# An embedding-interaction tower: the MLP of a step moved one step later and spread among the picks, first ids loaded up front

## The edit

The MLP of unit s-2, not s-1, stands in step s, its items one by one among the picks and turns (a pair of those after each). Each step now ends with the products of both its tiles. The MLP of the last unit but one stands behind the last products, ahead of the last unit's. The ids of the first step's picks 4 to 9 get places of their own (in `x1` and `hid2`, not yet used) and are asked for at the start; the weights of the second and third layer are loaded after the last pick of the first step. The last unit's split inputs lie in the space of table 0. VectorE makes all ten one-hots of a step, then the weighing of unit s-2, then the split of unit s-1. At the end, half of the last tile's writes to the scratch and one of its reads go through GpSimd's queue.

```diff
 def step_order(s):
     t = TILES * s
-    picks = [("pick", s, n) for n in range(NP)]
+    picks = woven([("pick", s, n) for n in range(NP)], turns(t), 2)
     if s == 0:
-        return picks[:2] + woven(picks[2:], turns(t) + turns(t + 1)[:1], 1) + prods_of(t) + turns(t + 1)[1:]
-    out = prods_of(t - 1) + woven(picks[:5], turns(t)[:3], 2)
-    out += woven(layers(s - 1), turns(t)[3:], 3) + picks[5:7] + [("y", s - 1, 0)] + woven(picks[7:], turns(t + 1)[:2], 1)
-    out += woven(prods_of(t), turns(t + 1)[2:], 2)
+        return picks + prods_of(t) + turns(t + 1) + prods_of(t + 1)
+    if s > 1:
+        picks = picks[:2] + woven(picks[2:], layers(s - 2), 2)
+    y = [("y", s - 2, 0)] if s > 1 else []
+    out = picks + prods_of(t)[:2] + y + prods_of(t)[2:] + turns(t + 1) + prods_of(t + 1)
     if s == STEPS - 1:
-        out += prods_of(t + 1) + [("last", c, 0) for c in range(KC1)] + layers(s)[NC1:] + [("y", s, 0)]
+        out += layers(s - 1) + [("last", 0, 0), ("y", s - 1, 0)]
+        out += [("last", c, 0) for c in range(1, KC1)] + layers(s)[NC1:] + [("y", s, 0)]
     return out
...
+        x1_half_last = [halves[:, 0, KC1 * h:KC1 * h + KC1, :, :].rearrange("p c h d -> p c (h d)")
+                        for h in range(HALVES)]
...
+        first_pids = [(x1[:, n, :] if n < KC1 else hid2[:, n - KC1, :]).bitcast(i32) for n in range(len(FIRST_PIDS))]
...
+        def pids_of(g):
+            if g in FIRST_PIDS:
+                return first_pids[g - PIDS_RING], first_pids_loaded[g - PIDS_RING], 16
+            use = g if g < PIDS_RING else g - len(FIRST_PIDS)
+            return pids[:, use % PIDS_RING, :], pids_loaded[use % PIDS_RING], 16 * (use // PIDS_RING + 1)
...
+            pool.wait_ge(pairs_loaded, LAST_UNIT * (16 * PAIR_LOADS))
             pool.wait_ge(x1_split, LAST_UNIT)
-            for t in range(UNIT_TILES):
-                tile = LAST_UNIT * UNIT_TILES + t
-                wait_written(pool, tile)
-                read_scratch(pool, tile, 1, last_pairs_loaded[t][1])
+            pool.wait_ge(prods_free, ALL_TILES * USES)
+            write_scratch(pool, ALL_TILES - 1, range(2, QUADS), last_written_pool)
+            wait_written(pool, ALL_TILES - 1)
+            read_scratch(pool, ALL_TILES - 1, 1, last_pairs_loaded[UNIT_TILES - 1][1])
...
             for g in range(PIDS_RING):
                 load_pids(g)
             high_half(0)
-            load_weights()
+            for g in FIRST_PIDS[:3]:
+                load_pids(g)
             high_half(1)
+            for g in FIRST_PIDS[3:]:
+                load_pids(g)
...
                         if item[0] == "pick" and s == 0 and item[2] + 2 < NP:
                             high_half(item[2] + 2)
+                        if item == ("pick", 0, NP - 1):
+                            load_weights()
...
-                for n in range(5):
+                for n in range(NP):
                     make_onehots(s, n)
+                if s > 1:
+                    weigh(s - 2)
                 split_unit(s - 1)
-                make_onehots(s, 5)
-                make_onehots(s, 6)
-                weigh(s - 1)
-                for n in range(7, NP):
-                    make_onehots(s, n)
 
             dve.wait_ge(bottom_loaded, UNITS * 16)
+            dve.wait_ge(shared_full, PLACE["pick", STEPS - 1, 0] + 1)
             split_x1([0], None, LAST_UNIT)
             for c in range(CHUNKS):
                 dve.wait_ge(last_pairs_loaded[0][c], 16 * READS_PER_CHUNK)
             split_x1(range(1, KC1), slice(0, 1), LAST_UNIT + 1)
+            weigh(LAST_UNIT - 1)
```

More of the change, by code:

```diff
@@ L49 @@
 PIDS_RING = 4
+FIRST_PIDS = range(PIDS_RING, NP)
 ONEHOT_RING = 10
@@ L193, in build @@
         pids_loaded = [sem(f"pids_loaded{n}") for n in range(PIDS_RING)]
+        first_pids_loaded = [sem(f"first_pids_loaded{n}") for n in FIRST_PIDS]
         table_loaded = [sem(f"table_loaded{n}") for n in range(STAGES)]
@@ L222, in build @@
         scratch_written = sem("scratch_written")
-        last_scratch_written = sem("last_scratch_written")
+        last_written_sp = sem("last_written_sp")
+        last_written_pool = sem("last_written_pool")
         last_h1_full = sem("last_h1_full")
@@ L241, in wait_written @@
             else:
-                queue.wait_ge(last_scratch_written, 16 * QUADS)
+                queue.wait_ge(last_written_sp, 16 * 2)
+                queue.wait_ge(last_written_pool, 16 * 2)
         def read_scratch(queue, tile, c, loaded):
@@ L325, in _ @@
                     else:
-                        write_scratch(sp, tile, range(2), last_scratch_written)
+                        write_scratch(sp, tile, range(2), last_written_sp)
                     if t == 0:
@@ L329, in _ @@
                             sp.wait_ge(x1_split, unit)
+                        else:
+                            sp.wait_ge(onehot_ready, NP * PICK_CHUNKS)
                         sp.dma_start(x1[:, 0, :], bottom_t[unit, :, :]).then_inc(bottom_loaded, 16)
@@ L335, in _ @@
                     else:
[L336 to L340, removed]
+                        for c in range(CHUNKS):
+                            if c != 1 or tile < ALL_TILES - 1:
+                                read_scratch(sp, tile, c, last_pairs_loaded[t][c])
+                if unit > 1:
+                    store_y(unit - 2)
+            store_y(LAST_UNIT - 1)
             store_y(LAST_UNIT)
@@ L347, in load_pids @@
                 s, n = divmod(g, NP)
-                act.dma_start(pids[:, g % PIDS_RING, :], pick_ids[s, n, :].partition_broadcast(128)
-                              ).then_inc(pids_loaded[g % PIDS_RING], 16)
+                place, loaded, _ = pids_of(g)
+                act.dma_start(place, pick_ids[s, n, :].partition_broadcast(128)).then_inc(loaded, 16)
             def load_weights():
@@ L371, in copy_shared @@
                     nc.scalar.copy(dst, bank[:, 0:STEP].rearrange("d (g x) -> d x g", g=QUADS)).then_inc(shared_free, 1)
-                    if s * NP + n + PIDS_RING < STEPS * NP:
+                    if NP <= s * NP + n + PIDS_RING < STEPS * NP:
                         load_pids(s * NP + n + PIDS_RING)
@@ L404, in copy_products @@
                                ).then_inc(prods_free, 1)
[L405 to L411, removed]
             def copy_last_h1():
@@ L469, in split_x1 @@
             def split_x1(chunks, cols, splits):
-                parts = [[x[0:DIM if c == 0 else PAIRS_PER_CHUNK, c, :] for x in (x1, x1_half[0], x1_half[1])]
+                to = x1_half if splits < LAST_UNIT else x1_half_last
+                parts = [[x[0:DIM if c == 0 else PAIRS_PER_CHUNK, c, :] for x in (x1, to[0], to[1])]
                          for c in chunks]
@@ L508, in make_onehots @@
                 g = s * NP + n
-                dve.wait_ge(pids_loaded[g % PIDS_RING], 16 * (g // PIDS_RING + 1))
+                ids, loaded, value = pids_of(g)
+                dve.wait_ge(loaded, value)
                 for c in range(PICK_CHUNKS):
@@ L519, in make_onehots @@
                     nc.vector.tensor_scalar(onehot[0:PICK_PART, w % ONEHOT_RING, :],
-                                            pids[0:PICK_PART, g % PIDS_RING, :],
+                                            ids[0:PICK_PART, :],
                                             row_id[0:PICK_PART, c:c + 1], None, ALU.is_equal).then_inc(onehot_ready, 1)
@@ L570, in pick, with layer1_chunk @@
                 return last
-            def layer1_chunk(n, c, dst):
+            def layer1_chunk(n, c, dst, x=x1_half):
                 used = slice(0, DIM if c == 0 else PAIRS_PER_CHUNK)
                 for wh, xh in PASSES:
-                    last = nc.tensor.matmul(dst, w1_half[wh][used, c, 128 * n:128 * n + 128], x1_half[xh][used, c, :],
+                    last = nc.tensor.matmul(dst, w1_half[wh][used, c, 128 * n:128 * n + 128], x[xh][used, c, :],
                                             start=(c == 0 and (wh, xh) == PASSES[0]),
@@ L587, in last_layer1 @@
                 for n in range(NC1):
-                    last = layer1_chunk(n, c, last_h1[n])
+                    last = layer1_chunk(n, c, last_h1[n], x1_half_last)
                     if c == KC1 - 1:
```

## What the kernel has to compute

```python
e = jnp.stack([tbl_0[ids[:, 0]], ..., tbl_26[ids[:, 26]]], axis=1)     # 2048 x 27 x 128
interactions = jnp.einsum('bfd,bgd->bfg', e, e)
x = interactions.reshape(B, 27 * 27)[:, TRIL_IDX]                      # 351 pairs
h = jnp.concatenate([r_bottom_mlp_out, x, r_bottom_mlp_out], axis=1)   # 128 + 351 + 128
h = jnp.maximum(h @ W_top1 + b_top1, 0.0)                              # 607 -> 512
h = jnp.maximum(h @ W_top2 + b_top2, 0.0)                              # 512 -> 256
y = h @ W_top3                                                         # 256 -> 1
```

## Where the time went without the edit

| | |
|---|---|
| time, median of 3 (lowest to highest) | 484.88 us (480.78 to 485.67) |
| profiled execution: time, span | 485.0 us, 483.2 us |
| TensorE matmul busy | 392.0 us (81%) |
| VectorE busy | 234.2 us (48%) |
| ScalarE busy | 161.1 us (33%) |
| GpSimd busy | 288.7 us (60%) |
| mean granted TensorE clock | 0.94 |

### Its profile

The page is one execution under the profiler, slowest core; times in us unless marked ns, Lnnn a source line. Parts: engine busy times, 40 slices in busy tenths (PEclk is TensorE's granted clock), DMA queues, the critical chain, the costliest instruction groups (busy, mean ns, idle before and its releaser), DMA issues.

```text
span 483.2 us, 8173 instructions
## 1 busy us (share of the span) xinstructions
PE 392.0 (81%) x3104; PEld 373.7 (77%) x3104; DVE 234.2 (48%) x747; ACT 161.1 (33%) x291; POOL 288.7 (60%) x283
## 2 busy tenths in 40 slices
PE   0819888698949999699968989599995999699937
PEld 0818788698948889689867989588896898688836
DVE  3929757464460907445263816518074543716020
ACT  2414353224412353134422343123531244222512
POOL 4777777776763777567774677647774687500020
PEclk9978999899988999799997999889997999989988
DMA  8993446233540236322461236402361214500120
GB/s 194 270 266 88 113 137 149 62 80 73 142 114 23 67 92 144 76 54 63 115 153 29 68 74 152 96 24 78 98 154 46 66 57 128 128 1 11 43 64 0
DMA packets 49909, 45.80 MB, mean 95 GB/s; under 512 B 29969, under 2 KB 41907, under 8 KB 49870
## 3 DMA queue, kind: packets, MB, share of 16 engines
q0 software_dynamic: 8832, 17.96, 15.4%
q1 hardware_dynamic: 27992, 16.05, 12.9%
q10 hardware_dynamic: 13046, 11.27, 10.2%
HBM read 39.27 MB, written 5.98 MB: 94 GB/s over the span
## 4 chain that ended last, share of the span: by engine, by line
PE 51%; DMA 23%; SPq 11%; DVE 7%; issue 4%; ACT 3%; ACTq 0%; DVEq 0%
PE shared L564 16%; PE prods L647 13%; PE shared L576 11%; DMA scratch<-products 11%; DMA x<-scratch 7%; PE shared L598 6%; SPq L251 6%; SPq L235 5%; DMA pids<-in_pick_ids 4%; PE turned L631 3%; DVE onehot L519 2%; ACT products L402 2%; DVE halves L448 2%; DVE x_half L476 1%; DMA products<-in_tbl 1%
## 5 line engine op out<-in xcount | busy, mean ns | idle before, releaser
L275 POOL DMA_INDIRECT rows<-in_tbl,gids x272 | 285.1, 1048 | 132.8 <-issue 76.2
L519 DVE TENSOR_SCALAR onehot<-pids,row_id 125x256 fp32r<-125x256 int32 x640 | 191.1, 373 | 174.4 <-PE shared L564 146.3
L564 PE MATMUL shared<-onehot,halves 125*128 125x256 f32 x1280 | 174.7, 292 | 25.5 <-DVE onehot L519 14.4
L564 PEld LDWEIGHTS shared<-onehot,halves 125*128 125x128 f32 x1280 | 162.1, 196 | 32.2 <-issue 21.5
L647 PE MATMUL prods<-features 128*108 128x108 f32 x1024 | 102.1, 259 | 12.3 <-ACT features L391 8.2
L647 PEld LDWEIGHTS prods<-features 128*108 128x108 f32 x1024 | 99.1, 175 | 15.6 <-ACT features L391 10.1
L576 PE MATMUL shared<-x_half,w_half 128*128 128x256 f32 (+1 forms) x336 | 57.1, 342 | 37.4 <-DVE x_half L480 37.4
L576 PEld LDWEIGHTS shared<-x_half,w_half 128*128 128x128 f32 (+1 forms) x336 | 54.6, 250 | 38.8 <-issue 38.8
L402 ACT COPY products<-prods 108x864 f32<-108x864 f32 x64 | 56.3, 879 | 60.3 <-PE prods L647 46.9
L371 ACT COPY features<-shared 128x256 f32<-128x256 f32 x80 | 29.8, 373 | 128.0 <-PE shared L564 128.0
L631 PE MATMUL turned<-ident,rows 128*128 128x128 f32 x272 | 41.9, 274 | 0.7 <-ACT features L391 0.7
(11 more groups left out here) (21 smaller groups left out, 48.3 us busy)
## 6 DMA issues: line engine op xcount, KB each, us to landing
pids<-in_pick_ids ACTq DMA_DIRECT2D x80, 128.0 KB
scratch<-products SPq DMA_DIRECT2D x62, 91.1 KB
products<-in_tbl SPq DMA_DIRECT2D x10, 448.0 KB
rows<-in_tbl,gids POOLq DMA_INDIRECT x272
x<-scratch SPq DMA_DIRECT2D x45, 52.0 KB
x<-in_bottom_t SPq DMA_DIRECT2D x8, 128.0 KB, 3.1
x<-scratch SPq DMA_DIRECT2D x45, 6.5 KB
hid<-in_w_pairs SPq DMA_DIRECT2D x3, 234.0 KB
```

The lines of the kernel that those rows point to most:

```text
L275: pool.indirect_dma_start(rows[:, q % ROW_SLOTS, j * DIM:(j + 1) * DIM], None, tables[f][:, :], bass.IndirectOffsetOnAxis(ap=gids[:, s, t ...
L519: nc.vector.tensor_scalar(onehot[0:PICK_PART, w % ONEHOT_RING, :], pids[0:PICK_PART, g % PIDS_RING, :], row_id[0:PICK_PART, c:c + 1], None ...
L564: last = nc.tensor.matmul(dst, halves[0:PICK_PART, n, c, half, :], onehot[0:PICK_PART, (g * PICK_CHUNKS + c) % ONEHOT_RING, :], start=(hal ...
```

## Expected

TensorE was taken to set the steady step's time. The terms, 484.9 - 37.4 - 12 - 6.7 - 8 + 12 + 4 + 3, gave about 440 us, adding up steps about 435; forecast 435 us, between 421 and 449.

## Timing with the edit

New time over old: 0.8674, so faster.

The changed kernel takes 420.07 us (419.79 to 420.44) against 485.27 us for the kernel before on the same chip: a ratio of 0.8674, 95% interval 0.8621 to 0.8727, or 65.2 us less. The profiled execution has a span of 418.6 us (before: 483.2).

A forecast was written before the change was run, and what follows sets the result against it.

The forecast's parts named there:

- The 37.4 us of waits for split inputs: In seven steady steps TensorE waits for split inputs ahead of the layer-1 block; reading one step later removes all 37.4 us.
- Some 12 us from the slow start of the blocks: Each block's first 36 layer-1 matmuls take 6.0 to 7.2 us, not 4.4; most of 14 us goes, 12 in the sum.
- The 6.7 us behind the last products: In the tail, about 10 us of matmuls of the last unit but one cover the 6.7 us wait for split inputs.
- 7 to 9 us at the start: Early ids and later weights take back 7 to 9 us of the 9.59 us wait for the fourth pick's ids.
- 12 us of new waits for the copies of transposed rows: Products wait for ScalarE's copies twice a step around the second tile's five-transpose block, about 1.5 us each: +12 us.
- 4 us in step 1, which has no MLP: Step 1's picks follow VectorE's one-hots at about 2.6 us each instead of 1.9: +4 us.
- 3 us of small waits in the tail: The longer tail behind the last products costs some 3 us of small waits.
- The sum: Whole kernel: 484.9 - 37.4 - 12 - 6.7 - 8 + 12 + 4 + 3 = about 440 us.
- The second reckoning: Whole kernel, new steps added up: 64 us for step 0, 42, six of 50, tail of 28; about 435 us.
- The rival, that the gathers starve: Row slots freed later starve GpSimd's gathers: 14 us of stalls a step, 490 us; slower given a chance of 0.03.

## Review

### Why the prediction was right in direction and too cautious

**The main cause.** TensorE stood still in every step until VectorE had split the inputs of layer 1, which came back from the scratch in HBM too late for their place: 37.4 us in seven steps and 6.7 us behind the last products. In one such wait and the block of matmuls behind it the granted clock was 0.72 and 0.74, and all layer-1 matmuls together took 13.6 us longer than after the change. Reading the inputs one step later removes the waits and the slow blocks. A kernel with this delay (and the changed start and tail), but with products, picks and the MLP block in their old places, took 414.88 us against 484.69 us before, and the whole change 420.07 us. A step in the middle of the kernel took 55.7 us before, 47.9 us with the delay alone and 47.8 us with the whole change: the delay carries the steady gain. Spreading the MLP among the picks and moving the products to the step's end add nothing as the change does them, because it also puts five transposes into one block; with these placed among the products a step took 45.4 us and the kernel 402.92 us.

**What a later place in the same step gives.** With the MLP kept in the next step, but behind its eighth pick, the wait shrank to 2.1 us at most, and the clock was 1.00 behind six of the seven waits (0.64 behind the first). Yet the kernel took 451.29 us. In the steps 14.2 us of waits remained; there VectorE began the split directly after 54 one-hots without a pause, so these waits were for its order of work and not for the data. Two picks in a row without other matmuls between them took up to 4.80 us, 4.07 at the step's beginning. And 6.1 us of waits stood open again behind the last products. Whether a later place would do if VectorE split the inputs earlier is not shown.

**The 37.4 us of waits for split inputs would go: right.** The trace after has no such wait.

**Some 12 us from the slow start of the blocks: right.** All layer-1 matmuls took 57.1 + 7.9 us before and 45.0 + 6.4 us after, 13.6 us less. Before, the granted clock was 0.72 in a wait and 0.74 in the block behind it, averages between its two levels of 1.2 and 2.4 GHz, and it is 1.00 in the full steps after. The Trainium skill, page "TensorE: Matmul & The Clock Gate", section "Part 1: The HAM clock gate", gives an idle state at 1.2 GHz and a busy state at 2.4 GHz; the trace agrees in kind, as the averages of 0.72 and 0.74 stand in the wait and right behind it.

**The 6.7 us behind the last products would be covered by the MLP of the last unit but one: right.** The wait is gone, with 1.0 us for ScalarE's copies next to it.

**7 to 9 us at the start: a little too much.** With the ids and weights of the start put back alone the kernel took 426.96 us, so the start is worth 6.9 us. The wait for ids was longer, 9.59 us; part of it was given back at the end of step 0, where the weights' loads, newly issued by ScalarE there, held up a copy for 2.04 us. TensorE waited 2.66 us, and the next products took 9.04 us instead of 6.33. With the delay alone ScalarE made that copy before it issued the same loads, and the products took 6.39 us.

**12 us of new waits for the copies of transposed rows: this is the step that failed.** The prediction expected the products to wait for ScalarE's copies in each step, because the second tile's five transposes now stand in one block, and put 12 us on top for it. The block does cost that much, even more: with the transposes placed one by one among the products the kernel took 402.92 us, 17 us less. But the prediction put at nothing the waits that go with the old order, which are part of the 484.9 us it started from: 8.9 us for the copies of turned rows, 4.6 us for the hidden activations of the old block, 3.6 us of issue and 0.6 us for a pick's copy, 17.7 us in all. The new order has 17.4 us for the copies of turned rows and 0.7 us for hidden activations, 18.1 us. The net is 0.4 us, not 12; in a steady step TensorE's idle time outside the wait for split inputs even fell, from 2.25 to 1.92 us. That the delay alone, in the old order, leaves TensorE idle for as long (39.4 us) as the whole change (39.5 us) says the same. The Trainium skill, page "Perfetto Trace Analysis", section "Optimizing Tensor Performance", advises that independent matmul groups rotate through PSUM banks so that copying one out overlaps the next group. Here the transposes rotate through two banks, and in a block TensorE still waited 0.67 us ahead of the third group; with products between them the wait is gone.

**4 us in step 1, which has no MLP: too much.** By the prediction's own prices, 2.6 us a pick instead of 1.9 for ten picks, it would even be 7 us. The five pairs of picks took 4.08, 4.08, 4.32, 4.80 and 4.80 us, 1.7 us above five of the first. That VectorE had one-hots in store fits the fast first pairs, but was not tested.

**3 us of small waits in the tail: too much.** Behind the last products TensorE waited 0.7 and 1.2 us for activations, and the second of these was there before.

**The sum.** With the terms as measured (the tail's 0.7 us is in the 0.4): 484.9 - 37.4 - 13.6 - 7.7 - 6.9 + 0.4 + 1.7 = 421.4 us, 1.3 us above the 420.07 measured. The 19 us put on top (12, 4 and 3) were 2.1. The terms aren't quite apart: the wait of 2.66 us in step 0 stands both in the 6.9 and in the 0.4. The prediction's own sum was 440 us, 20 too many; the 435 us came from a second reckoning.

**The second reckoning, step by step (64 us for step 0, 42 for step 1, six of 50, a tail of 28), did not check the first.** Measured were 68.3, 39.6, six of 47.84, and 23.7 us. The six steps make 13 of the 15 us; the rest nearly cancels, which is luck. The prediction doesn't say how it came to 50. An estimate from measured figures: 55.7 us of a step before, less its wait (37.4 / 7 = 5.3 us) and its share of the 12 us (1.7 us), leaves 48.7 us, so some 1.3 us of new waits a step seem to be in it, the fault of the first sum again.

**The rival, that the gathers starve: it didn't happen.** TensorE waited 2.2 us for gathered rows, once, in the first 46 us. The price of 490 us did not follow from 14 us a step either, as 55 us above 435 are four such steps. At the start the gathers aren't far from it: with the delay alone the chain that ended last runs through GpSimd's gathers up to 81 us, and TensorE waited 3.9 us for them.

### What to carry to other kernels

When an engine waits for data that go a long way round (here through HBM and back), read them one step later: the order of the rest can stay as it is, and the slow blocks behind the waits go too (484.69 to 414.88 us here). When a new order is costed, compare its small waits with those of the old order, which are already in the measured time; adding only the new ones leaves in the sum those that go. Don't place a group of short matmuls that share two banks in a block: put them between longer work, or the block can cost more than the new order gains (here 17 us against 12). And keep the issuing of transfers out of the way of the copy that the next matmuls need.

### What of the hardware was not expected

- A single wait of 2.66 us in step 0 was followed by products at a granted clock of 0.68 (9.04 us instead of 6.33). In the kernel whose MLP stood late in the same step, seven waits of 1.9 to 2.1 us stood at one place: behind the first the clock was 0.64 (4.55 us for 24 matmuls), behind the other six 1.00 (3.1 us). What tells them apart was not tried.
- Four loads issued from ScalarE's queue held its next copy back by 2.04 us, most of the 2.66 us that TensorE waited for it.
- With the transposes woven in, TensorE's matmul busy time fell too, from 379.1 to 374.2 us, with the same 3104 matmuls: besides 11.8 us of waits for the copies, 4.9 us came from there. The matmuls did not run shorter in sum: the times of the groups add up to 405.4 us in the changed kernel and to 407.1 us with the transposes woven in. They overlap more: where products and transposes follow each other without a wait, each change of group overlaps by some 0.16 to 0.2 us.
